# Second attention: the key projection of 512 tokens and 64 context rows cut into two equal units of 288 columns

## The edit

Tokens and context of the second attention share one buffer of 576 columns, context first, and the key columns of KS and k_parts take the same order. K now projects columns 0 to 287, KC columns 288 to 575, each with 12 matmuls of 288 columns. The steps are K in 6 to 9 and KC in 10 to 13, with 3 matmuls a step (before: K in 6 to 11 with 2, KC in 12 and 13 with 6); in group 1 of the first three batches K in 6 and 7, KC in 8 and 9 with 6 (before: K in 6 to 8 with 4, KC in 9 with 12).

```diff
-    spans = ((0, 4), (6, 3), (9, 1)) if turns else ((0, 4), (6, 6), (12, 2))
+    spans = ((0, 4), (6, 2), (8, 2)) if turns else ((0, 4), (6, 4), (10, 4))
...
-        xT_, cT_, QS_, KS_, VP_, ph_, pl_ = cut(RA, [
-            2 * KT * S, 2 * KT * C, 2 * HG * S, 2 * HG * NK, 5 * H * VW, PRING * S, PRING * S])
-        xT = xT_.rearrange("p (h k n) -> p h k n", h=2, k=KT)
-        cT = cT_.rearrange("p (h k n) -> p h k n", h=2, k=KT)
+        xc_, QS_, KS_, VP_, ph_, pl_ = cut(RA, [
+            2 * KT * NK, 2 * HG * S, 2 * HG * NK, 5 * H * VW, PRING * S, PRING * S])
+        xc = xc_.rearrange("p (h k n) -> p h k n", h=2, k=KT)
+        cT, xT = xc[:, :, :, 0:C], xc[:, :, :, C:NK]
...
# ScalarE's and VectorE's reading of a K or KC unit, both the same
-                        o, n = (S, C) if kind[1] == "C" else (0, S)
+                        o, n = (NK // 2 if kind[1] == "C" else 0), NK // 2
...
# TensorE, project()
-                                src, m = (cT, C) if kind[:2] == "KC" else (xT, S)
+                                half = int(kind[:2] == "KC")
+                                src = xT[:, d, k, :] if kind[0] == "Q" else \
+                                    xc[:, d, k, half * (NK // 2):(half + 1) * (NK // 2)]
+                                m = S if kind[0] == "Q" else NK // 2
                                 op = pe.matmul(dst[:, 0:m], W[:, "QK".index(kind[0]), a, k, c * P:(c + 1) * P],
-                                               src[:, d, k, :], start=start, stop=stop)
+                                               src, start=start, stop=stop)
...
# TensorE, scores()
-                        m = C if t == TT else P
-                        pe.matmul(bank[4 + n % 2][0:m, :], KS[0:ROWMAX + 1, c % 2, j, t * P:t * P + m],
+                        m, k0 = (C, 0) if t == TT else (P, C + t * P)
+                        pe.matmul(bank[4 + n % 2][0:m, :], KS[0:ROWMAX + 1, c % 2, j, k0:k0 + m],
```

More of the change, by code:

```diff
@@ L583, in stack @@
                     if c < 2 and 1 in xs:
-                        sp.dma_start(KS[ROWMASK:ROWMASK + 1, c % 2, heads, S:NK].bitcast(F32),
+                        sp.dma_start(KS[ROWMASK:ROWMASK + 1, c % 2, heads, 0:C].bitcast(F32),
                                      kbias[0:1, 1, ds(nb * C, C)].bitcast(F32).unsqueeze(1).to_broadcast([1, 2, C]))\
@@ L699, in constant_rows1 @@
                     for rows_of, n, src in ((QS[ROWMASK:ROWMASK + 1, slot, :, :], S, ones),
-                                            (KS[ROWMASK:ROWMASK + 1, slot, :, 0:S], S, zeros),
-                                            (KS[ROWMAX:ROWMAX + 1, slot, :, 0:S], S, ones),
-                                            (KS[ROWMAX:ROWMAX + 1, slot, :, S:NK], C, ones)):
+                                            (KS[ROWMASK:ROWMASK + 1, slot, :, C:NK], S, zeros),
+                                            (KS[ROWMAX:ROWMAX + 1, slot, :, C:NK], S, ones),
+                                            (KS[ROWMAX:ROWMAX + 1, slot, :, 0:C], C, ones)):
                         sp.dma_start(rows_of.bitcast(F32), src[:, 0:n].unsqueeze(1).to_broadcast([1, HG, n]))\
```

## The program it belongs to

```python
# 4 batches, x: 64 context rows, latents: 512 tokens, H = 512, NH = 16 heads, DH = 32
h = jnp.concatenate([x, latents], axis=1)             # 64 context rows + 512 token rows
q = (latents @ q_w + q_b).reshape(b, k_len, NH, DH)   # queries: the 512 tokens
kv = (h @ kv_w + kv_b).reshape(b, p + k_len, NH, DH, 2)
kmat, v = (kv[..., 0], kv[..., 1])
attn = jnp.einsum('bkhd,bnhd->bhkn', q, kmat) / DH
attn = jnp.where(full_mask[:, None, None, :], attn, -jnp.inf)   # masks context keys alone
attn = jax.nn.softmax(attn.astype(jnp.float32), axis=-1)
attn_out = jnp.einsum('bhkn,bnhd->bkhd', attn, v)
out = rmsnorm(attn_out @ out_w + out_b + residual, postnorm_w)
return jax.nn.gelu(out @ mlp_w1 + mlp_b1) @ mlp_w2 + mlp_b2 + residual
```

## Where the time went without the edit

| | |
|---|---|
| median of 3 runs | 1748.08 us (1745.1 to 1749.3) |
| profiled execution, span | 1735.0 us; no time of its own is listed |
| TensorE busy (matmuls) | 1595.1 us, 92% |
| TensorE weight loads | 1196.1 us, 69% |
| VectorE busy | 988.6 us, 57% |
| ScalarE busy | 693.3 us, 40% |
| GpSimd busy | 548.0 us, 32% |
| mean granted TensorE clock | 0.963 |
| chain that ended last | PE 77%, DVE 8%, issue 5%, ACT 5% |

### Profiler output for the unedited kernel

The page is one execution under the profiler, slowest core; times in us unless marked ns, Lnnn a source line. Parts: engine busy times, 40 slices in busy tenths (PEclk is TensorE's granted clock), DMA queues, the critical chain, the costliest instruction groups (busy, mean ns, idle before and its releaser), DMA issues.

```text
span 1735.0 us, 23377 instructions
## 1 busy us (share of the span) xinstructions
PE 1595.1 (92%) x7033; PEld 1196.1 (69%) x7033; DVE 988.6 (57%) x1625; ACT 693.3 (40%) x1275; POOL 548.0 (32%) x543
## 2 busy tenths in 40 slices
PE   4778787999999999799999999999987899999998
PEld 4667675767787878666666666666643677878886
DVE  4665656475333333477957886786888564333332
ACT  3443333332111111177837856783876341111110
POOL 3231235411304050543614433451476502222000
PEclk9888988999999999999999999999987999999999
DMA  5001104500101032723322423232231500000011
GB/s 187 4 31 44 55 31 140 212 19 13 37 12 36 0 109 76 220 94 103 100 83 74 133 65 112 88 107 78 95 90 44 212 13 31 18 24 24 0 49 48
DMA packets 60412, 126.19 MB, mean 73 GB/s; under 512 B 9990, under 2 KB 10379, under 8 KB 60323
## 3 DMA queue, kind: packets, MB, share of 16 engines
q1 hardware_dynamic: 53282, 102.13, 18.0%
q0 software_dynamic: 7040, 23.07, 4.2%
HBM read 90.25 MB, written 34.60 MB: 72 GB/s over the span
## 4 chain that ended last, share of the span: by engine, by line
PE 77%; DVE 8%; issue 5%; ACT 5%; DMA 2%; POOL 1%; SPq 0%; ACTq 0%; POOLq 0%; DVEq 0%
PE bank L2223 19%; PE bank L2235 19%; PE bank L2070 6%; PE bank L2106 4%; PE bank L2121 4%; PE bank L2066 3%; PE bank L2122 3%; PE bank L2083 3%; DVE RA L1378 3%; PE bank L2130 3%; PE bank L1892 2%; PE bank L1868 2%; PE bank L1943 2%; PE bank L1932 1%; PE bank L2087 1%
## 5 line engine op out<-in xcount | busy, mean ns | idle before, releaser
L2235 PE MATMUL bank<-W,RA 128*128 128x512 f32 x1536 | 378.0, 397 | 8.1 <-DVE RA L1378 7.9
L2223 PE MATMUL bank<-RA,W 128*128 (+1 forms) x1536 | 374.9, 396 | 2.7 <-issue 2.3
L2235 PEld LDWEIGHTS bank<-W,RA 128*128 128x128 f32 x1536 | 286.2, 188 | 79.9 <-DVE RA L1378 12.7
L2223 PEld LDWEIGHTS bank<-RA,W 128*128 128x128 f32 x1536 | 286.9, 188 | 74.9 <-issue 6.0
L928 POOL TENSOR_TENSOR RA<-FA,RA 128x512 fp32r<-128x512 f32 (+1 forms) x160 | 221.4, 1386 | 322.6 <-ACT FA L1197 322.1
L1270 ACT ACTIVATE FA<-bank,cols 128x512 f32<-128x512 f32 x128 | 88.2, 689 | 542.1 <-PE bank L2223 542.0
L1770 DVE CAST RA<-FA 128x512 fp32r<-128x512 f32 x128 | 62.3, 487 | 354.6 <-ACT FA L1270 354.4
L1378 DVE TENSOR_TENSOR RA<-FA,RA 128x512 fp32r<-128x512 f32 (+1 forms) x292 | 243.5, 834 | 8.2 <-ACT RA L1017 2.1
L1196 ACT ACTIVATE RA<-bank 128x512 fp32r<-128x512 f32 (+1 forms) x320 | 190.5, 595 | 116.1 <-PE bank L2106 113.5
L1617 DVE TENSOR_REDUCE FA<-bank 128x1 f32<-128x512 f32 x256 | 173.0, 688 | 67.0 <-PE bank L2083 59.1
L1197 ACT ACTIVATE FA<-bank 128x512 f32<-128x512 f32 (+1 forms) x320 | 189.3, 592 | 0.0
(11 more groups left out here) (154 smaller groups left out, 1819.2 us busy)
## 6 DMA issues: line engine op xcount, KB each, us to landing
RA<-k_parts SPq DMA_DIRECT2D x96, 144.0 KB
FA<-after_layer SPq DMA_DIRECT2D x12, 1024.0 KB, 5.9
RA<-q_parts SPq DMA_DIRECT2D x96, 128.0 KB
k_parts<-FA SPq DMA_DIRECT2D x16, 576.0 KB, 3.0
after_att<-FA SPq DMA_DIRECT2D x32, 256.0 KB, 2.0
q_parts<-FA SPq DMA_DIRECT2D x16, 512.0 KB, 2.6
raw<-in_L_xattn_mlp_w_dram POOLq DMA_DIRECT2D x32, 256.0 KB, 3.4
RA<-after_att SPq DMA_DIRECT2D x10, 512.0 KB, 6.9
```

The source lines that it names most:

```text
L2223: op = pe.matmul(bank[FC1_BANK[i]][:, :], W[:, slot, a, k, i * P:(i + 1) * P], yT_[:, ds(b * (2 * KT * S) + (d * KT + k) * S, S)], start=( ...
L2235: op = pe.matmul(bank[4 + t][:, :], gs[:, a, i, t * P:(t + 1) * P], W[:, slot + 1, d, i, :], start=(i == 0 and a == 0 and d == 0), stop=(i ...
```

## Measured

The edit hardly moved the run time (+0.38%).

The change makes the kernel slower. The median is 1750.54 us (20 runs, 1747.09 to 1755.45) against 1744.82 us of the kernel before, measured beside it (20 runs, 1738.12 to 1750.81); the ratio is 1.0038, 95% interval 1.0026 to 1.005.

The account below looks back on a forecast made before the run. TensorE was taken to bound the second attention's projection steps: a pair of units falls from 4.14 to 3.24 us, about 14 us over 16 pairs, 9 to 10 us after waits for ScalarE, giving 1738.5 us, between 1733 and 1745.

Parts of the forecast that it names:

- Which engine bounds the steps with projections, and what 24 matmuls of 288 cost: Second attention's projection steps: TensorE bounds; 24 matmuls at about 0.135 us take 3.24 us a pair, from 4.14.
- the third taken off: New steps 6 to 13: thin slack against ScalarE, so a third of the about 14 us gain may be lost.
- How much of it arrives: New steps 6 to 13: waits for ScalarE eat part of about 14 us, leaving 9 to 10 us less.
- the readings of the banks: Readings of projected keys from banks: 288 columns twice instead of 512 and 64, nearly the same work.
- The units' last step is the same, so nothing behind them moves: End of the key units: the last one ends at the same step, so the stacking transfers keep their time.
- The strongest way to the other side: Projection matmuls: 288 columns cost 0.20 us, pair 4.8 us, kernel about 1758 us; slower by over 0.3%: chance 0.04.

## Afterwards

### Why the prediction was wrong

- **Which engine bounds the steps with projections, and what 24 matmuls of 288 cost.** Right. The prediction said TensorE, and 0.13 to 0.14 us a matmul, so some 14 us less over 16 pairs of units. The chain of waits shows 0.40 us for three. Steps 6 to 13 became 0.65 to 1.55 us shorter a group. When VectorE was relieved in both kernels, the change was worth 14.05 us (maximum over half the columns) and 14.49 us (GpSimd's subtraction cut to 32 columns). That both come so near to the 14 us is partly luck: the kernels without the change ran part of one group at half clock (1.2 in place of 2.4 GHz; in one of the first three batches with the shorter maximum, in all three with GpSimd's cut) and those with it did not. Where both ran at full clock the change was worth 3.0 to 3.1 us a batch, against 3.8 by the matmuls alone; the missing fifth is the size that waits for ScalarE had there (2.4 us over three batches), so that term was of the right kind and smaller than the third taken off.

- **How much of it arrives.** This is the step that failed. The prediction checked the new steps against ScalarE alone (two readings of 0.595 us, 1.19 us a step), took off a third for its waits, and put VectorE at nothing, since the readings of the banks stay nearly the same work. It expected 9 to 10 us less, and the kernel took 5.7 us more. Of TensorE's new waits over three batches 10.0 us were for VectorE and 3.1 us for ScalarE, these right behind VectorE's. Per step VectorE reduces a maximum (0.688 us) and in half of the steps subtracts a low part (0.880 us on average in the kernel before, 0.68 us alone), besides sums and units. Its share of the whole span, 57%, hid that it was busy 22.7 of 28.1 us in a group and 6.63 of 7.37 us in the five steps ahead of the transpose of the row maxima. With TensorE's steps at 1.33 us it falls behind, and TensorE then waits for it at that transpose: 8.1 us over three batches, next to 0.5 before. The score matmuls stand behind the transpose, and the steps that follow already ran near ScalarE's pace before (6.83 us for six, with 1.19 us of readings in each), so the lost time is not caught up: in groups 0, 2 and 3 steps 14 to 19 became 1.3 to 1.8 us longer, where steps 6 to 13 had given 0.65 to 0.8. In group 1 the wait stood at the transposes of the next tokens, and the clock fell behind it: steps 14 to 19 took 10.02 us for 7.77. In all, over three batches, steps 6 to 13 gave back 11.5 us and steps 14 to 19 cost 21.4 us.

- **Why slower and not just the same.** Two things add to the wait itself. One is the clock: with the wait in group 1 the stretch at half clock grew from 3.4 to 6.8 us a batch, some 5 us over three batches by an estimate from the granted clock (0.95 and 0.90). The other is that VectorE became slower. More of its subtractions met GpSimd's, and the one issued second waits: one that takes 0.68 us alone took 1.75 us when it was issued 0.09 us behind GpSimd's. Of VectorE's 190 low parts, 46 took over 1 us where it had been 32, their mean for full tiles rose from 880 to 933 ns, and that of the join from 305 to 481 ns. In the second batch VectorE was busy 99.9 us over the four groups instead of 95.9 us with no more work. That without these waits it is in time is shown by the kernels with GpSimd's instruction cut short: VectorE's program was the same, and the loss of 5.7 us became a gain of 14.49 us. Less work of its own did it as well (14.05 us), so GpSimd is one of two ways to take VectorE's slack, not the only one. That lateness leads to more such meetings is how I read the two timelines; no run separates the two directions.

- **The wait can't be moved away.** Not in the prediction, but the first thing that one would try: with the transpose one step later the kernel took 1766.16 us, 1.0149 of the kernel before. The wait came back at step 18, where a maximum's bank was wanted (23.3 us of waits for VectorE in three batches, 23.1 in the changed kernel), and 61.4 us of the three batches ran at half clock, against 20.5 in the changed kernel.

- **The units' last step is the same, so nothing behind them moves.** Half right. The transfers of the stacked keys cost nothing new. But in group 1 of the first three batches, where the next batch's tokens are transposed as well, the units end by step 9 and the next tokens' transposes meet the late VectorE: 2.1 us at step 12 (1.8 at step 10 before), and the granted clock of the group fell from 0.95 to 0.90. With the old steps in this group alone its half clock was gone and the kernel took 1741.57 us, 1.001 of the kernel before.

- **The strongest way to the other side.** The prediction named a 288-column matmul that costs 0.20 us. It costs 0.13. The time did end on that side, but by a way that the prediction did not name.

- **What the change is not.** The layout alone (joint buffer, context first) took 1.0002 of the kernel before. The widths at the old steps took 1.0037, about the change itself, and the old widths at the new steps 1.0079, so either of the two alone brings the loss.

The main cause in one sentence: the change shortens a stretch in which TensorE was the limit, VectorE, slowed by GpSimd, had no slack to follow, and its lateness, with the half clock behind it, cost more than the stretch gave (21.4 us against 11.5 over three batches of the profiled executions, with 10.0 us more of waits for VectorE); the complete kernel that gives it slack (every context tile's low part on GpSimd) turned 1.0038 into 0.9918, while the same relief without the change gave 1.0.

### What to carry to other kernels

Before pricing a shorter TensorE stretch, count for every engine what one step asks of it, with the mean durations of the loaded kernel and not the shortest ones, and take the busy time of that stretch and not the share of the span (VectorE: 57% of the span, 90% of the five steps that mattered). When instructions of two engines hold each other up, giving the one more work can help, if it takes an instruction from the one that is late: here GpSimd got two more subtractions a group and the changed kernel went from 1.0038 to 0.9918 of the kernel before. A change that loses may be half of one that wins: judge it again after the new limit is relieved, in both kernels. And lay the granted clock of each stretch beside its time before a gain is put down to the edit: of 2.1 us that one group gained a batch when only the keys projected in it were cut evenly, about 1.7 were the clock, by an estimate from its granted share.

### What was unexpected in the hardware

The clock fell behind waits of well under a microsecond. With the transpose one step later, TensorE waited 0.66 us at step 18 and 0.46 us at the end of group 0, and from there its matmuls of 512 columns came every 0.42 us where they come every 0.23 us: the lower of its two levels, 1.2 in place of 2.4 GHz. TensorE's timeline of that stretch:

```profile
937.46 0.50 PE L2087 MATMUL bank<-RA 97*128 97x512 f32 x1 [0.66 <-DVE FA L1618]
...
940.37 0.76 PE L2110 MATMUL bank<-RA 98*128 98x512 f32 x1 [0.46 <-ACT FA L1198]
940.93 0.63 PE L2087 MATMUL bank<-RA 97*128 97x512 f32 x1
941.36 0.63 PE L2125 MATMUL bank<-RA 128*65 128x512 f32 x1
```

In the first three batches this kernel waited no longer for VectorE than the changed kernel, yet took 489.9 us against 470.5, with 61.4 us at half clock against 20.5. The changed kernel had longer waits at the transpose, up to 1.1 us, and its group 0 kept a clock of 1.00, so the length of one wait does not decide it; what does was not tried. And a join of 8 columns took 0.79 us in place of 0.17 us while an instruction of GpSimd ran, and ended with it; with GpSimd's instruction cut to 32 columns every join of the first three batches took 0.17 us.
